# Two attentions reordered at their starts and ends, and a masked copy of the values moved from VectorE to ScalarE

### What is the reference?

```python
x = x + tanh(g_xattn[0]) * L0_xattn(layernorm(x), ctx, mask, mask, Wq, bq, Wk, bk, Wv, bv)   # attention0
x = x + tanh(g_ffn[0]) * L0_ffn(layernorm(x), ...)        # mixture of 8 experts, top 2, and a shared one
x = x + tanh(g_xattn[1]) * L1_xattn(layernorm(x), ctx, Wq, Wk, Wv, Wo, q_norm_w, k_norm_w)   # attention1
x = x + tanh(g_ffn[1]) * L1_ffn(layernorm(x), w_gate, w_up, w_down)     # 8 bit activations, ternary weights

def _L0_xattn_ref(target, source, target_mask, source_mask, Wq, bq, Wk, bk, Wv, bv):
    ...                                   # 16 heads of 8 channels; queries and keys are 256 channels long
    dot = einsum('bhdt,bhds->bhts', q, k) / sqrt(HEAD_DIM)
    mask = target_mask[:, :, :, None] * source_mask[:, :, None, :]
    dot = mask * dot - (1.0 - mask) * NEG
    amap = softmax(dot, axis=-1) * mask
    out = einsum('bhts,bhds->bhdt', amap, v)

def _L1_xattn_ref(hidden_states, encoder_hidden_states, Wq, Wk, Wv, Wo, q_norm_w, k_norm_w):
    ...                                   # 16 query heads of 128 channels, 4 key and value heads
    q = rms_norm(q, q_norm_w); k = rms_norm(k, k_norm_w)
    probs = softmax(einsum('bqhd,bkhd->bhqk', q, k) * scale, axis=-1)
    out = einsum('bhqk,bkhd->bqhd', probs, v)
    return out.reshape(B, S, -1) @ Wo
```

### Which lines change?

In attention0 the second group of `x` and `ctx` is loaded right after the constants. GpSimd computes the first deviations before the mask, and its memsets wait until VectorE has written the first two normalised batches. ScalarE no longer waits for GpSimd's memsets before the gates' tanh. `place_v` is done by ScalarE, in two operations, after the twelfth exponential of a batch.

In the mixture VectorE computes the last attention factor before the first weight split, and TensorE does `logits(2)` before `turn(3)`.

In attention1's prologue the six projections of batch 0 go to six different PSUM banks, the four late weight splits are done early in the prologue, an exponential of one unused column is added there, and the key's transposition and normalisation come later. The last batch has an order of its own: its four scores go to four banks, two of them ahead of the output projection of the batch before, and its exponentials and maxima run ahead of the weighing.

```diff
@@ attention0, SyncE
                              (mask_out[:], mask_spread)):
                 sp.dma_start(dst, src).then_inc(s["consts_in"], 16)
+            load_x(1)
+            load_ctx(1)
             wait(sp, s["pool_set"], 3)
...
-                if -2 <= b < 1:
+                if -1 <= b < 1:
                     load_x(b + 3)
                     load_ctx(b + 3)
@@ attention0, VectorE
-            def place_v(n):
-                wait(dve, s["consts_in"], 16 * N_CONSTS)
-                wait(dve, s["pool_set"], 13)
-                wait(dve, s["v_psum"], n + 1)
-                wait(dve, s["pv_done"], 4 * (n - 1))
-                block = vst[n % 2][:, 0, :]
-                out = bass.AP(block.tensor, block.offset + 16, [list(block.ap[0]), [544, 2], [32, HEADS0], [1, HD0]])
-                keep = mask_col[:, n, :].unsqueeze(2).unsqueeze(3).broadcast_to([P, 2, HEADS0, HD0])
-                nc.vector.tensor_tensor(out, misc[:, 0:D].rearrange("p (c k d) -> p c k d", c=2, k=HEADS0), keep,
-                                        ALU.mult).then_inc(s["vst_done"], 1)
-
...
-                    if q == 2 and ready(b + 1):
-                        place_v(b + 1)
@@ attention0, ScalarE
+            def place_v(n):
+
+                wait(act, s["pool_set"], 13)
+                wait(act, s["v_psum"], n + 1)
+                wait(act, s["pv_done"], 4 * (n - 1))
+                for c in range(2):
+                    block = vst[n % 2][:, c, :]
+                    out = bass.AP(block.tensor, block.offset + 16, [list(block.ap[0]), [32, HEADS0], [1, HD0]])
+                    last = nc.scalar.activation(out, misc[:, c * P:(c + 1) * P].rearrange("p (k d) -> p k d", k=HEADS0),
+                                                ACT.Copy, scale=mask_col[:, n, c:c + 1])
+                last.then_inc(s["vst_done"], 1)
+
...
             act.wait_ge(s["consts_in"], 16 * N_CONSTS)
-            act.wait_ge(s["pool_set"], 13)
...
+                        if k == 11 and ready(b + 1):
+                            place_v(b + 1)
@@ attention0, GpSimd
             nc.gpsimd.memset(half_neg[:], -0.5).then_inc(s["pool_set"], 1)
+            pool.wait_ge(s["pool_set"], 1)
+            deviation(0)
             pool.wait_ge(s["weights_in"], 64)
             settle()
             for i, big in enumerate((NEG_HI, NEG_LO)):
                 nc.gpsimd.tensor_scalar(mask_neg[:, i, :], mask_in[:], big, -big, ALU.mult, ALU.add).then_inc(s["pool_set"], 1)
-            pool.wait_ge(s["pool_set"], 1)
-            deviation(0)
+            pool.wait_ge(s["xn_done"], 2)
@@ mixture
             logits(1)
+            logits(2)
             turn(3)
-            logits(2)
...
-            split_weights(0)
             dve.wait_ge(last_of["total_in_sem"], 16 * (B // 2))
...
+            split_weights(0)
             split_low(2)
@@ attention1
+    def sc_of(b, i):
+
+        return (sc + pj)[i] if b.is_number(B - 1) else sc[i % 2]
+
+    def pt_of(b, i):
+        return tr[1 - i % 2] if b.is_number(B - 1) else tr[0 if i else 1]
+
     def pj_of(a, c):
 
-        return sc[c - 4] if a.is_number(0) and c >= 4 else pj[c % 2]
+        return (pv, out, pj[0], pj[1], sc[0], sc[1])[c] if a.is_number(0) else pj[c % 2]
@@ attention1, TensorE
             project(first, 1)
-            transpose_k(first, False)
             wait(pe, s["xn_done"], 1)
             turn_first(xn, 0, tr[1]).then_inc(s["x_tr"], 1)
-            for c in range(2, 6):
-                project(first, c)
-            for i in range(2):
-                transpose_q(first, i)
+            project(first, 2)
+            project(first, 3)
+            transpose_k(first, False)
+            project(first, 4)
+            project(first, 5)
+            transpose_q(first, 0)
             transpose_in(fixed(1))
-            for i in range(2, 4):
+            for i in range(1, 4):
                 transpose_q(first, i)
...
-            step(fixed(B - 1), do_a=False, do_x=False)
-            project_out(fixed(B - 1), 3)
+            b = fixed(B - 1)
+            score(b, 0)
+            score(b, 1)
+            project_out(b.plus(-1), 3)
+            score(b, 2)
+            score(b, 3)
+            transpose_p(b, 0, False)
+            weigh(b, 0)
+            for i in range(1, HPK):
+                transpose_p(b, i, False)
+                project_out(b, i - 1)
+                weigh(b, i)
+            project_out(b, HPK - 1)
@@ attention1, VectorE
+            split_weights(EARLY, PIECES - 1)
+            combine(first)
+            normalise(first)
             sum_squares(first, 0)
-            combine(first)
-            scale(first, 0)
-            normalise(first)
...
+            split_weights(PIECES - 1, PIECES)
...
-            split_weights(EARLY, PIECES)
             step(fixed(0), before=False, bit=False)
...
-            step(fixed(B - 1), do_a=False, do_x=False, bit=False)
-            add_out(fixed(B - 1))
-            row_statistics(fixed(B - 1))
+            b = fixed(B - 1)
+            shift(b, 0)
+            shift(b, 1)
+            total(b, 0)
+            shift(b, 2)
+            total(b, 1)
+            add_out(b.plus(-1))
+            shift(b, 3)
+            total(b, 2)
+            split_out(b, 0)
+            total(b, 3)
+            split_out(b, 1)
+            row_statistics(b.plus(-1))
+            split_out(b, 2)
+            split_out(b, 3)
+            add_out(b)
+            row_statistics(b)
@@ attention1, ScalarE
+            split_weights(EARLY, PIECES - 1)
             square(first, 0)
             values(first)
+            nc.scalar.activation(unused[:], half_neg[:, 0:1], ACT.Exp)
+            split_weights(PIECES - 1, PIECES)
...
-            split_weights(EARLY, PIECES)
             for n in range(2):
                 step(fixed(n), bit=False)
...
-            step(fixed(B - 1), do_a=False, do_x=False, bit=False)
+            b = fixed(B - 1)
+            for i in range(3):
+                exp(b, i)
+            evacuate_p(b, 0)
+            split_out(b, 0)
+            exp(b, 3)
+            for i in range(1, HPK):
+                evacuate_p(b, i)
+                split_out(b, i)
```

More of the change, by code:

```diff
@@ L1314, in attention1 @@
     o_lo = [sb(f"o_lo{i}", [P, 512], F32R) for i in range(2)]
+    unused = sb("unused", [P, 1])
     bits = [sb(f"bits{i}", [P, BIT_COLS]) for i in range(2)]
@@ L1397, in project @@
                 bank = pj_of(a, c)
-                if first and c >= 4:
+                if first:
                     pass
@@ L1453, in transpose_p @@
                 for h in range(HPK):
-                    last = nc.tensor.transpose(tr[0 if i else 1][:, h * P:(h + 1) * P],
+                    last = nc.tensor.transpose(pt_of(b, i)[:, h * P:(h + 1) * P],
                                                probs[i][:, h * P:(h + 1) * P], ident[:])
@@ L1461, in score @@
                 wait(pe, s["qt_read"], 4 * b.number + i + 1)
-                wait(pe, s["sub_done"], 4 * b.number + i - 1)
+                wait(pe, s["sub_done"], 4 * b.number + (min(i, 1) if b.is_number(B - 1) else i) - 1)
                 for h in range(HPK):
-                    last = nc.tensor.matmul(sc[i % 2][:, h * P:(h + 1) * P], q_t[b.parity][:, i, h * P:(h + 1) * P],
+                    last = nc.tensor.matmul(sc_of(b, i)[:, h * P:(h + 1) * P], q_t[b.parity][:, i, h * P:(h + 1) * P],
                                             k_t[b.parity][:, i, :], start=True, stop=True)
@@ L1628, in shift @@
                 wait(dve, s["sc_ready"], 4 * b.number + i + 1)
-                nc.vector.tensor_reduce(top[:, 4 * i:4 * i + 4], heads(sc[i % 2][:]), AX.X, ALU.max).then_inc(s["max_done"], 1)
+                nc.vector.tensor_reduce(top[:, 4 * i:4 * i + 4], heads(sc_of(b, i)[:]), AX.X, ALU.max).then_inc(s["max_done"], 1)
                 wait(dve, s["max_done"], 4 * b.number + i + 1)
                 wait(dve, s["pt_tr"], 4 * (b.number - 1) + i + 1)
-                nc.vector.tensor_tensor(heads(probs[i][:]), heads(sc[i % 2][:]), spread(top[:, 4 * i:4 * i + 4]),
+                nc.vector.tensor_tensor(heads(probs[i][:]), heads(sc_of(b, i)[:]), spread(top[:, 4 * i:4 * i + 4]),
                                         ALU.subtract).then_inc(s["sub_done"], 1)
@@ L1726, in _ @@
                                            ALU.mult, ALU.mult).then_inc(s["eps_done"], 1)
+            split_weights(EARLY, PIECES - 1)
+            combine(first)
+            normalise(first)
             sum_squares(first, 0)
-            combine(first)
-            scale(first, 0)
-            normalise(first)
-            dve.wait_ge(s["eps_done"], 4)
-            evacuate_k(first)
             wait(dve, s["x_hi"], 1)
@@ L1735, in _ @@
             combine(fixed(1))
+            scale(first, 0)
+            normalise(fixed(1))
             sum_squares(first, 1)
+            split_weights(PIECES - 1, PIECES)
+            dve.wait_ge(s["eps_done"], 4)
+            evacuate_k(first)
+            sum_squares(first, 2)
```

(34 more changed lines are left out.)

### Where does the old version spend its time?

The page is one execution under the profiler, slowest core; times in us unless marked ns, Lnnn a source line. Parts: engine busy times, 40 slices in busy tenths (PEclk is TensorE's granted clock), DMA queues, the critical chain, the costliest instruction groups (busy, mean ns, idle before and its releaser), DMA issues. The chain is left out here.

```text
span 1063.1 us, 20817 instructions
## 1 busy us (share of the span) xinstructions
PE 935.2 (88%) x6663; PEld 729.2 (69%) x6670; DVE 766.9 (72%) x1443; ACT 562.2 (53%) x1087; POOL 350.7 (33%) x485
## 2 busy tenths in 40 slices
PE   1789999999798889999659999999999999985775
PEld 1555555555687778999448888888888888863554
DVE  5778888883476443565467888888888888765985
ACT  1067888876343322665244455555555555534774
POOL 4002222112107500000434444555555554323771
PEclk9989999998799899999879999999999999998999
DMA  3444554543125320553110000000000010000001
GB/s 107 133 137 161 159 163 153 154 136 93 51 75 166 112 80 21 160 179 123 47 60 16 11 26 25 25 25 25 25 25 25 25 30 1 1 1 1 21 25 35
DMA packets 63212, 75.32 MB, mean 71 GB/s; under 512 B 11155, under 2 KB 52068, under 8 KB 63140
## 3 DMA queue, kind: packets, MB, share of 16 engines
q1 hardware_dynamic: 60068, 66.00, 19.9%
q0 software_dynamic: 3072, 8.39, 2.5%
HBM read 40.35 MB, written 21.10 MB: 58 GB/s over the span
## 5 line engine op out<-in xcount | busy, mean ns | idle before, releaser
L519 ACT ACTIVATE a_probs<-a_p 128x512 f32<-128x512 f32 x256 | 140.1, 595 | 57.6 <-PE a_p L311 55.5
L398 DVE TENSOR_REDUCE a_mx<-a_p 128x4 f32<-128x1024 f32 x128 | 153.4, 1220 | 15.5 <-PE a_p L289 15.5
L311 PE MATMUL a_p<-a_stack 32*128 32x256 f32 x512 | 93.0, 333 | 16.5 <-ACT a_probs L519 12.4
L311 PEld LDWEIGHTS a_p<-a_stack 32*128 32x128 f32 x512 | 60.9, 187 | 63.6 <-ACT a_probs L519 43.8
L1772 ACT ACTIVATE c_sq<-c_pj 128x512 f32<-128x512 f32 x78 | 46.5, 596 | 84.8 <-PE c_pj L1413 83.9
L1487 PE MATMUL c_out<-c_late_hi,c_o_hi 128*128 128x256 f32 x256 | 87.1, 340 | 1.7 <-DVE c_o_lo L1644 1.7
L1925 POOL DMA_INDIRECT c_gathered<-results_dram,index x32 | 35.4, 1107 | 153.5 <-DVE c_wqk L1725 146.0
L1899 POOL TENSOR_TENSOR c_rms<-c_ms,c_half_neg 128x4 f32<-128x4 f32 x80 | 81.3, 1016 | 12.2 <-POOL c_ms L1896 0.6
L1904 POOL TENSOR_TENSOR c_probs<-c_probs,c_inv 128x512 f32<-128x512 f32 x64 | 66.3, 1036 | 45.6 <-DVE c_inv L1639 45.6
L1606 DVE TENSOR_REDUCE c_ssq<-c_sq 128x4 f32<-128x512 f32 x80 | 54.4, 680 | 28.4 <-ACT c_sq L1772 28.4
L289 PE MATMUL a_p<-a_stack 31*128 31x256 f32 x512 | 68.0, 349 | 7.3 <-DVE a_mx L398 4.5
(11 more groups left out here) (353 smaller groups left out, 2681.7 us busy)
## 6 DMA issues: line engine op xcount, KB each, us to landing
a_stack<-a_split SPq DMA_DIRECT2D x48, 256.0 KB
stage<-in_mix_w_dram SPq DMA_DIRECT2D x19, 384.0 KB, 3.3
stage<-in_att_w_dram SPq DMA_DIRECT2D x10, 512.0 KB, 3.7
rows_dram<-a_zeros SPq DMA_DIRECT2D x13, 384.0 KB, 3.7
two_xn<-rows_dram SPq DMA_DIRECT2D x39, 128.0 KB, 2.8
results_dram<-kept_row_y SPq DMA_DIRECT2D x39, 128.0 KB, 1.7
a_bit_f<-in_bit_w_dram SPq DMA_DIRECT2D x12, 256.0 KB, 3.1
c_bits<-in_bit_w_dram SPq DMA_DIRECT2D x12, 256.0 KB, 2.8
```

What stands on the lines that cost most here:

```text
L311: last = nc.tensor.matmul(p2[k % 2][:, c * D:(c + 1) * D], stacks[n % SLOTS][rows, g, 1, c * P:(c + 1) * P], stacks[n % SLOTS][rows, g, 0, ...
L398: nc.vector.tensor_reduce(out, p1[pair][:].rearrange("p (i c s) -> p i c s", i=2, c=2), AX.X, ALU.max, negate=True).then_inc(s["max_done"], 1)
L519: nc.scalar.activation(probs[g % 2][:, j, :, :].rearrange("p c t -> p (c t)"), p2[k % 2][:], ACT.Exp).then_inc(s["exp_done"], 1)
```

### What were the times without the change?

| what | value |
|---|---|
| median of three executions | 1065.65 us (1060.42 to 1068.56) |
| the profiled execution | 1064.69 us |
| its span | 1063.1 us |
| TensorE matmul busy | 935.2 us (88%) |
| VectorE busy | 766.9 us (72%) |
| ScalarE busy | 562.2 us (53%) |
| GpSimd busy | 350.7 us (33%) |
| mean granted TensorE clock | 0.958 of full speed |

### Faster or slower?

The edit cost 0.65% of the run time.

| | before | after |
|---|---|---|
| median of 17 executions | 1063.28 us | 1070.12 us |
| lowest and highest | 1060.42 to 1079.39 | 1064.2 to 1077.55 |
| the profiled execution | 1064.69 us | 1072.56 us |
| its span | 1063.1 us | 1070.9 us |
| mean granted TensorE clock, profiled execution | 0.958 | 0.937 |

The kernel after takes 1.0065 times as long, with a 95% interval of 1.0038 to 1.0092: slower by 0.65%, some 7 us, where I had forecast 14.5 us less (1051 us, range 1043 to 1060). Some executions of a kernel come out over 1.5% above its fastest; the ratios to before leave these out, so that a ratio can differ from that of two medians.

The account below looks back on a forecast made before the run. Attention0's steady part was taken as limited by TensorE together with ScalarE. Start -8, copy +7.5, attention1's prologue -8, last batch -5.5 and mixture -0.5 summed to -14.5 us: 1051 us, range 1043 to 1060.

Parts of the forecast that it names:

- The copy's own price: Attention0's steady part: the values' copy on ScalarE delays each batch's thirteenth exponential, 0.5 us in 15 batches, 7.5 us lost.
- VectorE's relief: Attention0's steady part: the 0.42 us of work and 0.52 of waiting that VectorE gains buys nothing.
- The start: Attention0's start: normalisations ahead of the memsets gain 6 us; taking the values' copy from VectorE there gains about 2 more.
- Attention1's prologue: Weight splits, a load and a table load behind a 7.37 us wait, done in the prologue's waits: 8 us gained with its rest.
- The fear that the splits, put early, would only carry the wait over: Attention1's prologue: early splits only shift the 7.4 us wait there, 2 us lost in the prologue; part of the 1068 us case.
- The last batch of attention1: About 25 us long with waits such as 3.08 us before a total; scores and exponentials ahead of the output save 5.5.
- the mixture's two moves: Mixture: its two moves give perhaps 0.5 us.
- a rival that I had named, of 1068 us: Whole kernel: wait shifted into attention1's prologue, copy 0.8 us a batch; 8 and 4 gained, 12 and 2 lost: 1068 us.

### Why was the prediction wrong?

The kernel was forecast to take 1051 us, 14.5 less than before, and took 1070.12 where the kernel before takes 1063.28. The forecast added up 8 us gained at attention0's start, 7.5 lost by the moved copy, 8 gained in attention1's prologue, 5.5 in its last batch and 0.5 in the mixture.

The main cause: the copy of the values, moved to ScalarE, made each batch of attention0 0.33 us longer, and in those longer batches TensorE's granted clock fell to half from about 168 us on. With the copy put back on VectorE and all the rest of the change kept, the kernel took 1047.1 us in place of 1070.12, 0.9856 (0.9833 to 0.988) of before. The rest of the change gains about 15 us; the copy loses about 23.

**The step that failed: no term for the clock.** The sum had the moved copy as 0.5 us in 15 batches and nothing more, as if TensorE ran at the same rate in a batch of any length. The granted clock before was 1.00 in attention0 from 76 to 252 us, and the forecast took it as given, without a reason. It was not: after, it fell to one half for part of each batch between 168 and 220 us and came back, and from 232 to 284 us it stayed at 0.50, the lower of the two levels (1.2 GHz). Ahead of the first fall TensorE did what it had done in the batches before, at a full clock: 13.35 us a batch in place of 13.02, with its longest wait 0.68 us in both. In the trace this cost 23.6 us: the stretch from the evacuation of batch 7 to the mixture grew from 108.86 to 135.11 us, of which 2.6 are the longer batches themselves. By the medians it is less: of the 23 us that the copy cost in all, 5 are the longer batches, which leaves 18.

That what TensorE does in the longer batch let it fall, and not the longer batch as such, is shown too. Two matmuls of 128x512 a batch, with an unused result, put where TensorE waited 0.68 us, brought the kernel after from 1070.12 to 1055.6 us; the granted clock was 1.00 from 100 to 220 us and the batches still took 13.36. Whether the added work counts or the wait that it fills, no run separates. The new start isn't the reason: with the copy alone moved and the old start kept, the kernel took 1.0194 times (1.0157 to 1.0231) the time before, at a mean clock of 0.935 to 0.941 in place of 0.953 to 0.962. The Trainium skill says on its page "TensorE: Matmul & The Clock Gate", in the section "Part 1: The HAM clock gate", that the default state is throttled and activity releases the throttle; the trace agrees as far as it goes: the pieces with a fallen clock stand at 0.50 for 52 us on end, and at the start of the kernel after the same two matmuls took 1.19 us before TensorE's first long run of matmuls and 0.70 behind it. The same page, in "A second HAM failure mode: psum-queue depth-cycling", tells of another kernel, in which short idle times between groups of matmuls let the clock swing between its two levels; the stretch from 168 to 204 us looks like that, with 0.53, 1.00, 0.66, 1.00 and 0.50 in five of its pieces of 4 us. Why the fall began in that batch, and not in one of the six equal ones before it, no run shows.

**The copy's own price** was right in kind and too high: 0.33 us a batch in place of 0.5, 5 us in place of 7.5. The mechanism was as I had it: the copy pushes the thirteenth exponential of a batch back, and no slack follows. The values come out of TensorE just before the next exponential's scores, so the copy cannot use the 0.83 us for which ScalarE idles there. Of two operations of about 0.3 us I had counted 0.5 us as delay; the pair took 0.62, but it began 0.08 us before the weighing and overlapped the next exponential's start, so it delayed that by 0.32. Two copies of the same 128x128 shape that wait for nothing, beside the copy on VectorE, left the batch at 13.02 us and the time at 0.9857 (0.9777 to 0.9938) of before. The Trainium skill, on the page "ScalarE: Activation LUTs", section "What ACT_TABLE_LOAD costs", gives 186 ns and 0.833 ns an element, 93 ns more for a scale from memory, and 93 ns of overlap: an estimate of 2 x 386 - 93 = 679 ns for the pair, where the trace has 0.62 us for the copy of the values and 0.69 for the pair that reads a constant.

**VectorE's relief was worth nothing** in the steady part, as forecast. Where it had waited 0.52 us and copied for 0.42, it now waits 0.69 us for the next scores.

**The start** came out right in sum, by other terms: 8 us forecast (6 by the normalisations, 2 by taking the copy from VectorE), 7.6 found. The normalisations gave theirs: TensorE's first projection began 5.9 us earlier and the first exponential 6.3 (46.88 us in place of 53.22). The copy gave nothing that the traces show: with it back on VectorE and the rest kept, the first exponential began at 46.77 us. The rest, up to 7.6 at the second batch's output, comes with a dip of the clock that was shallower after (0.89 from 60 to 76 us in place of 0.79), which nobody had forecast; that part is luck. The two normalisations took 1.00 us in place of 6.06 once GpSimd's memsets (its filling of buffers, some 6 us) came after them. The Trainium skill's page "SBUF — State Buffer", section "Who interferes with whom", says that GpSimd and certain VectorE operations lock each other out of a shared port pair; the trace agrees as far as these 5 us go, which also the kernels with the copy back and with the fillers gained (1.00 and 1.01 us).

**Attention1's prologue** was right: 8 us forecast for it, 9.6 found. The wait of 7.37 us behind weight splits, a load and a table load is down to 1.39 us, and the first full step begins 8.3 us earlier, counted from attention1's first matmul. The fear that the splits, put early, would only carry the wait over came true in small part: beside the splits the batch's second group of projections began 12.89 us after attention1's first matmul, where it had been 11.46.

**The last batch of attention1** gave 2.0 us and not 5.5, the other term that was mis-sized by much. I had looked at waits such as the 3.08 us before a total, and these did vanish. But TensorE's order there is a transposition, the output projection of the part before, then the weighing. So each weighing stands behind a projection, which waits for the two halves of the part before: the four projections began at 960.62, 964.64, 968.67 and 972.71 us, 4.0 us apart, with ScalarE and VectorE idle 2.4 to 3.3 us in each round. Scores and exponentials done ahead of that chain do not shorten it; this is read from the trace, and no run tried another order.

**The small terms**: the mixture's two moves gave 0.4 us (0.5 forecast), and the last layer was 0.8 us shorter. Neither can be told from the scatter of the traces, which is 0.9 us for the same code of the mixture and 5.8 for that of the last layer.

Without the clock the trace adds up to 7.8 - 23.6 = -15.8 us, next to the forecast of -14.5. That this is so near is in part luck: the last batch missed by 3.5 us, and the copy's smaller price and the prologue's larger gain made 4 us good. Near the measured time lay a rival that I had named, of 1068 us, but neither of its mechanisms took place: it had the wait of attention1 carried over into the prologue at a loss, and the copy at 0.8 us a batch.

### What carries over to other kernels?

Where TensorE is the engine that the others keep busy, keep a loss of clock as a rival with a price of its own before pricing a delay. Nothing in the trace before told how near it was: TensorE's busy share (37.4 of 40 us) and longest wait (0.68 us) were the same in the batches that kept the clock and in those that lost it. Once the clock has fallen, the count of matmuls in a stretch shows it, and the busy share does not. Two matmuls put into TensorE's wait are a cheap test. Before moving an operation to an engine with idle time, ask whether its input is there when that idle time begins: 0.6 us of ScalarE cost nothing where it waited for nothing, and 0.33 us a batch plus the clock where it waited for TensorE. And try a change of many parts with its parts apart, for one of them can hide the gain of all the others, as 23 us hid 15 here.

### What did the runs show of the hardware that I had not expected?

- A batch of 13.35 us in place of 13.02 with the same matmuls, in which TensorE never waits more than 0.7 us at a time, went with a fall to half of TensorE's clock. Six such batches ran at a full clock before it; in the profiled execution of the kernel with the copy alone moved (1102.13 us), only one.
- Two added matmuls of 128x512 a batch, whose results nobody uses, made the kernel 14.5 us faster (1070.12 to 1055.6 us).
- At a full clock and partly at half clock TensorE's busy time in 40 us is the same, 37.2 to 37.6 us.
- The granted clock reads 1.00 in the first 46 us of all these traces, although TensorE was slow there: the two 128x256 matmuls of the queries' projection took 1.19 us at 10 us and 0.70 us at 48 us in the kernel after, on either side of the burst of fillers. At the start of these traces the durations, not the clock column, tell the level.
